# Moving one split ahead of the later angle tables, and the tables into the first steps of the head pipeline

**Profiler page.** How to read it: one execution, slowest core, us unless ns; L and a number is a source line. 1 busy time by engine, 2 the same in 40 slices (tenths; PEclk the granted TensorE clock), 3 DMA queues, 4 the chain that set the end, 5 groups by cost and what they waited for, 6 DMA issues and landing times.

```text
span 211.8 us, 4437 instructions
## 1 busy us (share of the span) xinstructions
PE 191.8 (91%) x1303; PEld 180.6 (85%) x1303; DVE 130.7 (62%) x363; ACT 98.8 (47%) x278; POOL 105.0 (50%) x118
## 2 busy tenths in 40 slices
PE   0688709979999999999999999999999999999992
PEld 0465609979999999999999999999999999999991
DVE  4999996866465555546556655556555555555653
ACT  2552233544454555555555555555555555555331
POOL 3789958804444444444444444444444444544000
PEclk9999955999999999999999999999999999999999
DMA  3900804306737565565565565565666665566332
GB/s 99 336 34 10 239 4 149 102 0 199 197 111 243 164 212 183 196 206 185 202 194 197 203 197 194 193 199 199 200 192 195 193 204 196 194 198 211 99 110 99
DMA packets 20788, 35.67 MB, mean 168 GB/s; under 512 B 3574, under 2 KB 3990, under 8 KB 20652
## 3 DMA queue, kind: packets, MB, share of 16 engines
q1 hardware_dynamic: 20780, 35.58, 52.6%
HBM read 27.10 MB, written 8.47 MB: 168 GB/s over the span
## 4 chain that ended last, share of the span: by engine, by line
PE 77%; DVE 17%; issue 1%; ACT 1%; DMA 1%; DVEq 0%
PE ffn_ps L841 44%; PE conv_ps L827 26%; PE ffn_ps L856 4%; DVE ang_c L581 3%; PE zt_ps L851 2%; DVE sin_f L670 1%; DVE amp_f L672 1%; DVE amp_c L666 1%; DMA modes<-modes_in 1%; DVE o_sb L729 1%; DVE ang_c L584 1%; DVE ang_f L602 1%; DVE c L758 1%; DVE ang_c L590 1%; ACT c_hi L472 1%
## 5 line engine op out<-in xcount | busy, mean ns | idle before, releaser
L331 POOL TENSOR_TENSOR u_lo<-u_raw,u_hi 128x512 fp32r<-128x512 f32 x32 | 41.4, 1295 | 80.2 <-ACT u_hi L398 80.2
L841 PE MATMUL ffn_ps<-w_hi,c_hi 128*128 128x292 f32 (+1 forms) x256 | 78.7, 307 | 0.2 <-DVE o_sb L729 0.2
L841 PE MATMUL ffn_ps<-w_hi,c_lo 128*128 128x292 f32 (+1 forms) x256 | 74.2, 290 | 0.0
L841 PE MATMUL ffn_ps<-w_lo,c_hi 128*128 128x292 f32 (+1 forms) x256 | 73.9, 289 | 0.0
L841 PEld LDWEIGHTS ffn_ps<-w_hi,c_hi 128*128 128x128 f32 x256 | 48.6, 190 | 0.5 <-issue 0.3
L841 PEld LDWEIGHTS ffn_ps<-w_lo,c_hi 128*128 128x128 f32 x256 | 48.7, 190 | 0.0
L841 PEld LDWEIGHTS ffn_ps<-w_hi,c_lo 128*128 128x128 f32 x256 | 48.5, 189 | 0.0
L335 POOL TENSOR_TENSOR t_lo<-t_raw,t_hi 128x512 fp32r<-128x512 f32 x31 | 40.4, 1303 | 4.2 <-DVE t_lo L717 2.0
L760 DVE TENSOR_TENSOR c_lo<-c,c_hi 128x512 fp32r<-128x512 f32 x32 | 22.2, 692 | 27.6 <-ACT c_hi L472 27.6
L827 PE MATMUL conv_ps<-u_hi,t_lo 128*128 128x512 f32 (+3 forms) x128 | 27.1, 335 | 5.9 <-DVE t_lo L717 5.9
L402 ACT ACTIVATE t_hi<-t_raw 128x512 fp32r<-128x512 f32 x32 | 20.2, 630 | 19.5 <-DMA t_raw<-kpad 19.5
(11 more groups left out here) (144 smaller groups left out, 205.7 us busy)
## 6 DMA issues: line engine op xcount, KB each, us to landing
u_raw<-u_in SPq DMA_DIRECT2D x32, 256.0 KB, 3.1
t_raw<-kpad SPq DMA_DIRECT2D x32, 256.0 KB, 3.7
x_sb<-x_in SPq DMA_DIRECT2D x32, 256.0 KB, 3.1
out<-o_sb SPq DMA_DIRECT2D x32, 256.0 KB, 2.0
w_raw<-wt_in SPq DMA_DIRECT2D x1, 1024.0 KB, 7.3
la<-la_in SPq DMA_DIRECT2D x1, 256.0 KB
lb<-lb_in SPq DMA_DIRECT2D x1, 256.0 KB
const<-const_in SPq DMA_DIRECT2D x1, 160.5 KB, 2.4
```

Source lines behind the costliest of these rows:

```text
L331: P_.tensor_tensor(u_lo[:, p], u_raw[:, p], u_hi[:, p].bitcast(f32), ALU.subtract).then_inc(u_lo_ready, 1)
L841: mm = nc.tensor.matmul(ffn_ps[:, p, bank, 0:cols.stop - cols.start], cc[:, p, j * P:(j + 1) * P], w[:, j, cols], start=(n == 0 and j == 0 ...
```

**Starting point.**

| what | before |
|---|---|
| time, median of 3 runs | 214.87 us (214.1 to 215.21) |
| span of the profiled execution | 211.8 us |
| TensorE matmuls busy | 191.8 us, 91% of the span |
| VectorE busy | 130.7 us, 62% |
| ScalarE busy | 98.8 us, 47% |
| GpSimd busy | 105.0 us, 50% |
| mean granted TensorE clock | 0.976 |
| chain that ended last | PE 77%, DVE 17% |

**Computes.**

```python
K = 2.0 * einsum('hn,hnl->hl', Cs, exp(P)).real          # P = dtA * arange(512)
u_m = u * mask
y = irfft(rfft(u_m, n=2*L) * rfft(K, n=2*L))[..., :L] + u_m * D
y = y * mask                                              # conditioner's output
z = einsum('bth,erh->bter', y, lora_A[active])            # 4 experts of rank 8
alpha = softmax(log(prior + EPS) + y @ router_W.T + router_b)   # over the 4
out = x + y @ W_base.T + b_base + sum_e alpha_e * (z_e @ lora_B_e) * 2.0
```

**Patch.** On VectorE, t_lo of head 0 is computed before the angle tables of the second and third batch; these tables (`angles`) go into steps 0 and 1, after the head's own work. Their sines on ScalarE move to the same steps, `sides` from steps 0 and 1 to 1 and 2, the k products from after steps 1 and 3 to after 2 and 4, `k_out` from steps 2 and 4 to 3 and 5, and the stores of each batch from two steps (2 and 3, 4 and 5) to one (3, 5). On GpSimd the split of t for head 1 goes ahead of the decays of the second batch.

```diff
--- before.py
+++ after.py
@@ -283,8 +283,8 @@
                         for stored_k in k_stored:
                             sp.wait_ge(stored_k, 16 * GH)
                     load_t(s + 2, p)
-                if not inner and 2 <= s < 6:
-                    store_k(s // 2, ((0, 1), (2, 3))[s % 2])
+                if not inner and s in (3, 5):
+                    store_k(s // 2, range(GH))
 
             steps(sp, step, 0, H + 3)
             for p in range(2):
@@ -369,9 +369,9 @@
 
             pool.wait_ge(w_hi_ready, 2)
             P_.tensor_tensor(w_lo[:, :, 0:L], w_raw[:, :, :], w_hi[:, :, 0:L].bitcast(f32), ALU.subtract).then_inc(w_ready, 1)
-            decays(*BATCHES[1])
             pool.wait_ge(t_lo_ready, 1)
             split_t(1, 1)
+            decays(*BATCHES[1])
             decays(*BATCHES[2])
 
             def split(h, p, inner):
@@ -432,8 +432,6 @@
             k_out(0, (2, 3))
             for p in range(2):
                 split_t(p, p, 16)
-            sines(1)
-            sines(2)
 
             def step(s, p, inner):
                 q = 1 - p
@@ -472,7 +470,9 @@
                     nc.scalar.activation(c_hi[:, p], c[:, p], ACT.Copy).then_inc(c_hi_ready, 1)
                 if last:
                     turned(h)
-                if not inner and s in (2, 4):
+                if not inner and s in (0, 1):
+                    sines(s + 1)
+                if not inner and s in (3, 5):
                     k_out(s // 2, (2, 3))
 
             steps(act, step, 0, H + 2)
@@ -696,8 +696,8 @@
             V.scalar_tensor_tensor(lora_b[b_rows, :], lora_b[b_rows, :].bitcast(f32), const[b_rows, C_LAST:C_LAST + 1],
                                    b_raw[b_rows, :], ALU.mult, ALU.add).then_inc(lora_b_ready, 1)
 
-            for batch in BATCHES[1:]:
-                hs = slice(*batch)
+            def angles(n):
+                hs = slice(*BATCHES[n])
                 t_c = did(coarse_turns(hs))
                 t_f = did(fine_turns(hs))
                 after(t_c)
@@ -759,8 +759,10 @@
                     dve.wait_ge(c_hi_ready, s + 1)
                     V.tensor_tensor(c_lo[:, p], c[:, p], c_hi[:, p].bitcast(f32), ALU.subtract).then_inc(c_lo_ready, 1)
                 if not inner and s in (0, 1):
-                    sides(s + 1)
-                if not inner and s in (2, 4):
+                    angles(s + 1)
+                if not inner and s in (1, 2):
+                    sides(s)
+                if not inner and s in (3, 5):
                     k_out(s // 2, (0, 1))
 
             steps(dve, step, 0, H + 3)
@@ -881,9 +883,9 @@
             pe.wait_ge(lora_b_ready, 2)
             for s in range(1, 2 * LOOP[0]):
                 step(s, s % 2, False)
-                if s == 1:
+                if s == 2:
                     k_products(1)
-                if s == 3:
+                if s == 4:
                     pe.wait_ge(k_ready_dve, 4)
                     pe.wait_ge(k_ready_act, 4)
                     k_lag0(2)
```

**After the run.** Change in run time: +1.6%.

The changed kernel took 218.00 us (median of 4 runs, 217.62 to 218.22), the kernel before 214.49 us beside it (213.73 to 215.21): ratio 1.0164, 95% interval 1.0122 to 1.0205. The profiled execution of the changed kernel took 218.22 us with a span of 216.4 us.

What follows compares the result with a forecast made beforehand. TensorE was taken to set the pace once the loop runs, VectorE before that. VectorE's terms put the first o_sb at 49.1 us, against a block start of 49.43: -0.3 us, so 214.6 us, range 212.9 to 216.1.

Steps and rivals of the forecast that it cites:

- the visible hole: TensorE's 5.93 us wait for t_lo of head 0; t_lo was expected near 24.9 instead of 31.3 us.
- hardly on the path: Claim that TensorE's wait for t_lo mostly does not set the time, since VectorE does the same work by 50 us.
- the sum of VectorE's chain: VectorE from 24.70 us to the first o_sb: terms -0.6, +0.7, -0.5, -0.4, +0.15, +1.2, moving its end from 48.56 to 49.1 us.
- GpSimd's disturbance: If GpSimd disturbs VectorE's side multiplies less, head 2's feed-forward block starts at 47.8 us: 1.6 us won, 213.3 us.
- TensorE's clock as the danger: Clock falls later, head 1's projection onward at half speed to about 45 us: block near 50.6, kernel 216.0 us; slower 0.22.
- new holes: TensorE's waits for the splits of head 2, near 34 to 38 us, expected with the new order.
- main case: Head 2's feed-forward block waits for the first o_sb at 49.1 us; shift -0.3 us, time 214.6 us.
- a shift at one block: The -0.3 us at head 2's feed-forward block, which started at 49.43 us before, carried whole to the end: 214.6 us.

**Why the prediction was wrong.**

**The main cause of the slowdown** is the order on VectorE: the angle tables of two batches of heads, which stood in front of all heads, now stand between the work of the first heads, and their side multiplies, k products, copies and stores follow up to a step later. The last batch's side multiplies, 3.6 us, thereby went from ahead of head 0's logits to ahead of head 0's residual (`o_sb`, the addition that ends a head), which ended at 50.83 us in place of 48.56. With t_lo moved alone and the tables left in front, the kernel took 215.52 us (ratio 1.0054, at most 1.0091); with the tables in the first steps 218.00 us (1.0164, at least 1.0122). With the last batch's tables one step later still it took 220.48 us (1.0264, an interval that overlaps the full change's), where TensorE waited 2.56 us for the second head's residual; two more table loads of ScalarE are in that run. So the loss from these moves together is shown; their shares are not.

A good measure is the time on TensorE from head 0's transpose (of `z_rows`, the first matmul of a head's experts) to head 3's: 17.19 us before, 17.18, 21.29 and 24.27 us in these three. In the changed kernel TensorE waited 3.28 us for head 0's `z_rows` (1.18 before) and ran the matmuls behind it at the low clock, 1.3 us more. It then did 1.1 us of k products that stood ahead of head 0 before, and waited 1.46 us ahead of head 2's transpose for a late load. These three make up 3.8 of the 4.10 us.

**Right: the early t_lo fills the visible hole.** It ended at 24.35 us (24.9 forecast), and TensorE's wait of 5.93 us was gone.

**Right: the hole was hardly on the path.** The first convolution ended over 6 us earlier, but head 0's transpose came at 44.89 us instead of 45.61. Its logits stand behind the same tables in either order.

**Wrong, the step that failed first: the sum of VectorE's chain.** The prediction carried over each operation's old duration and had the first residual end at 49.1 us; it ended at 50.83. No operation was added; four stretches were longer: the first batch of angles 4.27 us in place of 3.93, c_lo of head 1 1.07 for 0.69, the second batch of angles 3.09 for 2.75, the second batch's side multiplies 4.03 for 3.31. They sum to 1.8 us, all of the error; the chain's start and its two waits were off as well (-0.5, +0.7 and -0.2 us) and cancel. The new order set these operations beside other work of GpSimd. The angle multiply of 256 elements took 0.51 us before, and in the changed kernel:

```profile
35.88 1.49 DVE L581 TENSOR_TENSOR ang_c<-turn,const 128x256 f32<-128x256 f32 x1
```

```profile
35.37 1.73 POOL L335 TENSOR_TENSOR t_lo<-t_raw,t_hi 128x512 fp32r<-128x512 f32 x1
```

The Trainium skill, page "SBUF — State Buffer", section "Who interferes with whom", says that a VectorE instruction with two inputs in SBUF contends with a GpSimd instruction that reads SBUF, and that such contention is an exclusive lock. The trace agrees: where all but one head of the last side multiplies was left out, a multiply of 32 elements took 1.28 us beside a GpSimd subtraction of 1.28 us. The prediction did name GpSimd's disturbance, but only as a gain if it were less.

**Half right: TensorE's clock as the danger.** The prediction priced new holes at half clock with a start of head 2's feed-forward block at 50.6 us and a time of 216.0, but kept as its main case a TensorE that is ready for that block at 47.8 us. The clock did fall (0.54 from 38 to 42 us, 0.69 from 46 to 50), and TensorE came to the block at 50.98 us without a wait, with 1.1 us of k products just ahead of it. But this was not the limit alone: with the k products put into TensorE's hole, it was ready at 49.6 us and waited 1.69 us for VectorE's residual, and the ratio stayed (1.0156); with dummy matmuls that held the clock at 1.00 to 42 us the kernel took 217.95 us. Two limits ended 0.15 us apart in the changed kernel, the residual at 50.83 us and TensorE's own row at 50.98; lifting one only shows the other. The other side shows too: with the loads of head 5 issued earlier, the clock was 0.50 from 46 to 50 us and TensorE came to the block 1.1 us behind the residual.

**Wrong: a shift at one block taken as the shift of the end.** Head 1's transpose was 1.75 us late, head 6's 4.31. Two terms were missing. The loads of head 5 stand in SyncE's queue behind the store that waits for the first residual: issued at 51.73 us in place of 49.45, and 4.41 us under way, they held head 2's transpose for 1.46 us. And the four stores of the last batch, now in a row (1.75 us of the queue from 68.12 us), pushed back the loads of head 8 and held head 5's transpose for 1.07 us. Both waits went when the loads were issued ahead of the store, and the stores in pairs a head earlier; the time then was 216.67 us, at a ratio of 1.0129. So their going is shown, but not that it brings the time back.

**Open.** How the 1.1% between the early t_lo alone and the full change divides among VectorE's order, the clock, the k products and SyncE's queue. No run held TensorE's clock up from 44 to 50 us. The repairs of the queue brought ratios of 1.0124 to 1.0129, all of them together with the k products in the hole 1.0124, but their intervals overlap that of the full change (and that of all of them that of t_lo alone). Leaving out seven eighths of the last batch's side multiplies gave 217.41 us, yet it freed VectorE for only 0.6 us, so the case of a VectorE without that work wasn't tried.

**What to carry to other kernels.**

A large wait on the busiest engine is worth filling only if what follows it isn't held by the same producer: here 5.9 us of wait was filled, and the transpose that needs the same VectorE came 0.7 us earlier. The Trainium skill ("Perfetto Trace Analysis", section "Optimization Strategy") advises finding the gaps and making their dependencies start sooner; this case agrees for the gap, whose 5.93 us went, while the kernel became 1.6% slower. The work displaced has to land somewhere, and where each engine takes its instructions in the order written it lands ahead of something else. When work moves later on an engine, list what now stands behind it, residuals, logits, and the loads queued behind a store that waits for them, and price two-input VectorE operations anew wherever GpSimd runs beside them.

**What the runs showed of the hardware.**

- Beside GpSimd, the length of a VectorE operation hardly mattered: 32 elements 1.28 us, 256 elements 1.52 us. With GpSimd idle, in the run with the last batch's tables one step later still, the multiply of 256 elements took 0.42 us:

```profile
52.72 0.42 DVE L666 TENSOR_TENSOR amp_c<-amp_c,sin_c 128x256 f32<-128x256 f32 x1
```

- With dummy matmuls in one hole of TensorE, the fall of the clock moved to the next: 1.00 until 42 us, then 0.65 and 0.50, after an idle stretch of 5.21 us.
